# Stores of sixteen blocks across the borders of tiles, in a ring of four slots instead of eight

## The chip, the cores and the metric

The kernel runs on one core of one Trainium2 chip. The metric is the device time of a run in microseconds. Before the change three runs took 1335.71, 1335.85 and 1335.94 us, a median of 1335.85.

## The reference

The input x is float32 of shape (4096, 32, 64): 4096 samples, 32 fields, 64 numbers for each. W has a 64 x 64 matrix for each of the 496 pairs of fields i < j. The output is float32 of shape (4096, 496, 64):

```
xi = x[:, IDX_I, :]
xj = x[:, IDX_J, :]
out = jnp.einsum('bpd,ped->bpe', xi, W) * xj
```

So field i of each sample goes through the pair's matrix, and the result is multiplied by field j, element by element. The output is 520 MB; x is 34 MB and W 8 MB.

## The kernel before, in words

The batch is cut into 8 tiles of 512 samples. Everything is laid out with the 64 numbers of a field on 64 partitions, so that two fields, or two pairs, fill the 128, and the 512 samples of the tile lie along the row. The host permutes inputs and outputs accordingly, outside of the time. In SBUF stand all of W (`w_t`), one tile of x (`x_t`, 16 slabs of two fields) and a ring of slots for the output (`store_ring`, 128 KB a partition).

A *block* is the output of two pairs for one tile: 128 partitions by 512 samples, a row of 2 KB. A tile has 248 blocks, made in 128 *steps*. A step of form "two" (120 of them) makes two blocks: TensorE multiplies two matmuls into a PSUM slot of two banks (line 227), and VectorE multiplies that with a slab of x into the ring, 1024 numbers a partition (line 198). A step of form "inner" (8 of them) makes one block in two multiplications of half the partitions (line 194). There are four PSUM slots; `step_ready` tells VectorE that a step's products are there, and `step_done` tells everybody else that a step's blocks are in the ring.

The steps of a tile go by quads k = 0 to 7 of four fields. Quad k sends its fields to all later slabs, so the first quad has 30 steps that read slabs 2 to 15 in turn, and the last has two. x is loaded in 8 groups of two slabs, a quad each.

Five queues run side by side, and each is in program order:

- SyncE issues the stores (line 148). A store is eight blocks, a DMA of 2 MB with 16 KB rows. A tile has 31 stores, all eight tiles 248. SyncE waits on `step_done` for the step that ends the store's last block, and then issues. Each of the eight slots of the ring has a semaphore of its own, `stored`. At the end SyncE waits for all slots (line 151).
- ScalarE issues the loads: for tile 0 the groups of x (line 162) and the eight parts of W (line 157) in turn, and for the later tiles each group of x as soon as the last step of the tile before that reads it is done. Group 7 comes free with the last step of a tile, group 6 two steps earlier, group 5 eight.
- TensorE waits for its PSUM slot (`step_done` of four steps before), for the group of x that holds its senders, and in tile 0 for the part of W.
- VectorE waits for `stored` of a slot where a step begins a store that reuses one, for the groups of x as it comes to them (`x_loaded`; in a tile's first 30 steps it comes to all of them, to group 6 at the 11th step and to group 7 at the 13th), and for `step_ready` (line 190).
- The DMA engines serve the queue of the stores (q1) and that of the loads (q10).

Nothing is planned at run time; what sets the order is these waits. The wait of SyncE and the wait of VectorE on the ring are the places that the change touches.

Of the kernel before, what the change touches and what calls it, by code (L numbers as in the profile page):

```python
# [6 lines left out]
DIM = 64  # L7
P = 2 * DIM
PAIRS = FIELDS * (FIELDS - 1) // 2
COLS = 512  # L10
# [28 lines left out]
def block_pairs(step):  # L39

    if step[0] == "inner":
        k = step[1]
        return [((4 * k + 2, 4 * k + 3), (4 * k, 4 * k + 1))]
    return [tuple((i, j) for j in fields_of_slab(step[3])) for i in step[1:3]]
# [3 lines left out]
BLOCKS = len(BLOCK_PAIRS)  # L48
# [3 lines left out]
def pair_index(i, j):  # L52
    return i * (2 * FIELDS - i - 1) // 2 + j - i - 1


PAIR_ORDER = [pair_index(i, j) for pairs in BLOCK_PAIRS for i, j in pairs]
# [22 lines left out]
assert W_PAIRS == len(W_SIDES[1]) == PAIRS // 2  # L79
W_LOADS = 8  # L80
W_LOAD_PAIRS = W_PAIRS // W_LOADS
STORE_BLOCKS = 8
STORES = BLOCKS // STORE_BLOCKS
LOAD_SLABS = 2
LOADS = SLABS // LOAD_SLABS

# [1 line left out]
def field_interaction_kernel(nc: bass.Bass, x_dram: bass.AP, w_dram: bass.AP, out_dram: bass.AP):  # L88
    fp32 = mybir.dt.float32
    ALU = mybir.AluOpType  # L90

    TILES = x_dram.shape[0]
    N_STEPS = len(STEPS)
    BANKS = 2
    PSUM_SLOTS = 4
    STORE_SLOTS = 8

    first_block, n = [], 0
    for step in STEPS:
        first_block.append(n)  # L100
        n += len(block_pairs(step))

    def slabs_read(step):
        if step[0] == "inner":
            return {2 * step[1], 2 * step[1] + 1}
        return {step[3], step[1] // 2, step[2] // 2}

    load_free = [max(o for o, s in enumerate(STEPS) if any(m // LOAD_SLABS == g for m in slabs_read(s)))
                 for g in range(LOADS)]
    w_load_end = [max((max(w) + 2 - 1) // W_LOAD_PAIRS for w in W_WINDOWS[:o + 1]) for o in range(N_STEPS)]  # L110
    w_load_end = [min(e, W_LOADS - 1) for e in w_load_end]

    def store_slot(t, s):
        return (t * STORES + s) % STORE_SLOTS

    def stores_before(t, s):
        return (t * STORES + s) // STORE_SLOTS

    ctx = ExitStack()
    with ctx:  # L120
        def sem(name):
            return ctx.enter_context(nc.semaphore(name))

        w_t = ctx.enter_context(nc.sbuf_tensor("w_t", [P, W_PAIRS * DIM], fp32))
        x_t = ctx.enter_context(nc.sbuf_tensor("x_t", [P, SLABS, COLS], fp32))
        store_ring = ctx.enter_context(nc.sbuf_tensor("store_ring", [P, STORE_SLOTS * STORE_BLOCKS * COLS], fp32))
        products = ctx.enter_context(nc.psum_tensor("products", [P, PSUM_SLOTS, BANKS * COLS], fp32))

        x_loaded = [sem(f"x_loaded{g}") for g in range(LOADS)]
        w_loaded = [sem(f"w_loaded{c}") for c in range(W_LOADS)]  # L130
        step_ready = sem("step_ready")
        step_done = sem("step_done")
        stored = [sem(f"stored{s}") for s in range(STORE_SLOTS)]

        block = ctx.enter_context(nc.Block())

        def half(h):
            return slice(h * DIM, (h + 1) * DIM)

        @block.sync  # L140
        def _(sp):
            for t in range(TILES):
                for s in range(STORES):
                    slot = store_slot(t, s)
                    last = max(o for o in range(N_STEPS) if first_block[o] < (s + 1) * STORE_BLOCKS)
                    sp.wait_ge(step_done, t * N_STEPS + last + 1)
                    at = slot * STORE_BLOCKS * COLS
                    sp.dma_start(out_dram[t, s], store_ring[:, at:at + STORE_BLOCKS * COLS]) \
                        .then_inc(stored[slot], 16)
            for slot in range(STORE_SLOTS):  # L150
                sp.wait_ge(stored[slot], 16 * len(range(slot, TILES * STORES, STORE_SLOTS)))

        @block.scalar
        def _(act):
            def load_w(c):
                at = slice(c * W_LOAD_PAIRS * DIM, (c + 1) * W_LOAD_PAIRS * DIM)
                act.dma_start(w_t[:, at], w_dram[c]).then_inc(w_loaded[c], 16)

            def load_x(t, g):
                if t:  # L160
                    act.wait_ge(step_done, (t - 1) * N_STEPS + load_free[g] + 1)
                act.dma_start(x_t[:, g * LOAD_SLABS:(g + 1) * LOAD_SLABS, :].rearrange("p m b -> p (m b)"),  # L162
                              x_dram[t, g]).then_inc(x_loaded[g], 16)

            load_x(0, 0)
            load_x(0, 1)
            load_w(0)
            for g in range(2, LOADS):
                load_x(0, g)
                if g % 2:  # L170
                    load_w(g // 2)
            for c in range(LOADS // 2, W_LOADS):
                load_w(c)
            for t in range(1, TILES):
                for g in range(LOADS):
                    load_x(t, g)

        @block.vector
        def _(dve):
            for t in range(TILES):  # L180
                x_seen = 0
                for o, step in enumerate(STEPS):
                    slot = (t * N_STEPS + o) % PSUM_SLOTS
                    s, q = divmod(first_block[o], STORE_BLOCKS)
                    if q == 0 and stores_before(t, s):
                        dve.wait_ge(stored[store_slot(t, s)], 16 * stores_before(t, s))
                    while x_seen <= max(slabs_read(step)) // LOAD_SLABS:
                        dve.wait_ge(x_loaded[x_seen], 16 * (t + 1))
                        x_seen += 1
                    dve.wait_ge(step_ready, t * N_STEPS + o + 1)  # L190
                    at = (store_slot(t, s) * STORE_BLOCKS + q) * COLS
                    if step[0] == "inner":
                        for h, m in enumerate((2 * step[1] + 1, 2 * step[1])):
                            last = nc.vector.tensor_tensor(  # L194
                                store_ring[half(h), at:at + COLS], products[half(h), slot, h * COLS:(h + 1) * COLS],
                                x_t[half(h), m, :], ALU.mult)
                    else:
                        last = nc.vector.tensor_tensor(  # L198
                            store_ring[:, at:at + 2 * COLS].rearrange("p (q b) -> p q b", q=2),
                            products[:, slot, :].rearrange("p (q b) -> p q b", q=2),  # L200
                            x_t[:, step[3]:step[3] + 1, :].to_broadcast([P, 2, COLS]), ALU.mult)
                    last.then_inc(step_done, 1)

        @block.tensor
        def _(pe):
            for t in range(TILES):
                x_seen = w_seen = 0
                for o, step in enumerate(STEPS):
                    so_far = t * N_STEPS + o
                    slot = so_far % PSUM_SLOTS  # L210
                    if so_far >= PSUM_SLOTS:
                        pe.wait_ge(step_done, so_far - PSUM_SLOTS + 1)
                    if step[0] == "inner":
                        banks = (1, 0)
                        lower, upper = 4 * step[1], 4 * step[1] + 2
                    else:
                        banks = (0, 1)
                        lower, upper = step[1:3]
                    while x_seen <= max(lower, upper) // 2 // LOAD_SLABS:
                        pe.wait_ge(x_loaded[x_seen], 16 * (t + 1))  # L220
                        x_seen += 1
                    while t == 0 and w_seen <= w_load_end[o]:
                        pe.wait_ge(w_loaded[w_seen], 16)
                        w_seen += 1
                    for h, sender in enumerate((lower, upper)):
                        at = W_WINDOWS[o][h] * DIM
                        last = nc.tensor.matmul(products[:, slot, banks[h] * COLS:(banks[h] + 1) * COLS],  # L227
                                                w_t[half(h), at:at + P], x_t[half(h), sender // 2, :],
                                                start=True, stop=True)
                    last.then_inc(step_ready, 1)  # L230
# [32 lines left out]
```

## Time and profile before

| | |
|---|---|
| median of three runs | 1335.85 us |
| the profiled execution | 1335.42 us |
| its span, first to last instruction | 1333.6 us |
| mean granted clock of TensorE | 0.981 |
| DMA, mean over the span | 422 GB/s, 562.43 MB |
| written to HBM | 520.09 MB |
| store, issue to landing, median | 36.6 us |

The span leaves out 1.8 us of the execution. Packets of a queue are single rows that one of the 16 DMA engines moves; a queue's share is the time of its packets as a part of 16 engines' time, and where packets overlap a little the sum of the shares can pass 100%. A wait is put down to what came last.

### The profile page before, as it was taken

Reading aid. Unit: us, or ns where it says so; the run is one execution under the profiler, and the core shown is the slowest. Engines: PE = TensorE matmul, PEld = TensorE weight load, DVE = VectorE, ACT = ScalarE, POOL = GpSimd, SP = SyncE. Lnnn points to the kernel's source line nnn. Section 1 sums busy time; section 2 is a strip of 40 time slices with the busy share of each in tenths; the row PEclk is TensorE's granted clock in tenths of the full one; section 3 lists DMA queues with packets and bytes.
Section 4 is the critical chain, followed back from the end, with each engine's and each line's share of the span. In section 5 each row is a group of like instructions: output and inputs, shape, how many; then the busy total and the mean of one; then the engine's idle time right before and its main releaser. Section 6 shows DMA issues by size and latency. Waiting matters only on the chain.

```text
span 1333.6 us, 9978 instructions
## 1 busy us (share of the span) xinstructions
PE 1159.3 (87%) x4096; PEld 314.0 (24%) x4096; DVE 1190.8 (89%) x1088; POOL 0.2 (0%) x4
## 2 busy tenths in 40 slices
PE   7999889888898888988898888989889898899980
PEld 2222222222222222222222222222222222222220
DVE  6999989999898889999899998989989999899990
POOL 0000000000000000000000000000000000000000
PEclk9999999999999999999999999999999999999995
DMA  9999999999999999999999999999999999999995
GB/s 381 428 431 429 426 430 431 429 430 427 430 426 425 430 426 429 426 429 427 427 427 428 428 426 429 429 426 428 427 427 429 427 427 427 428 430 427 427 428 228
DMA packets 46126, 562.43 MB, mean 422 GB/s; under 512 B 5120, under 2 KB 5120, under 8 KB 14336
## 3 DMA queue, kind: packets, MB, share of 16 engines
q1 hardware_dynamic: 35712, 520.11, 91.6%
q10 hardware_dynamic: 10368, 41.69, 7.7%
q8 instruction: 32, 0.52, 0.1%
q14 instruction: 14, 0.11, 0.0%
HBM read 41.68 MB, written 520.09 MB: 421 GB/s over the span
## 4 chain that ended last, share of the span: by engine, by line
DMA 73%; DVE 20%; issue 4%; PE 0%; ACTq 0%; DVEq 0%
DMA out_laid<-store_ring 73%; DVE store_ring L198 18%; DVE store_ring L194 2%; DMA w_t<-in_w 1%; PE products L227 0%; ACTq L162 0%; DVEq L120 0%
## 5 line engine op out<-in xcount | busy, mean ns | idle before, releaser
L227 PE MATMUL products<-x_t,w_t 64*128 64x512 f32 x4096 | 1159.3, 645 | 137.4 <-DVE store_ring L198 105.0
L198 DVE TENSOR_TENSOR store_ring<-products,x_t 128x1024 f32<-128x1024 f32 x960 | 1105.0, 1217 | 105.5 <-DMA out_laid<-store_ring 93.1
L227 PEld LDWEIGHTS products<-x_t,w_t 64*128 64x128 f32 x4096 | 314.0, 186 | 981.8 <-DVE store_ring L198 893.9
L194 DVE TENSOR_TENSOR store_ring<-products,x_t 64x512 f32<-64x512 f32 x128 | 87.9, 687 | 4.3 <-DMA out_laid<-store_ring 2.4
L251 POOL MEMSET const-bfloat16-1.0<- 128x1 bf16 x1 | 0.1, 102 | 0.0
L251 POOL MEMSET const-uint8-127<- 128x1 uint8 x1 | 0.1, 101 | 0.0
L251 POOL MEMSET const-float32-0.0<- 128x1 f32 x1 | 0.1, 99 | 0.2 <-issue 0.2
L251 POOL MEMSET const-float32-1.0<- 128x1 f32 x1 | 0.1, 98 | 0.0
## 6 DMA issues: line engine op xcount, KB each, us to landing
out_laid<-store_ring SPq DMA_DIRECT2D x248, 2048.0 KB, 36.6
x_t<-in_x ACTq DMA_DIRECT2D x64, 512.0 KB, 11.1
w_t<-in_w ACTq DMA_DIRECT2D x8, 992.0 KB, 28.4
```

The lines of the kernel that those rows point to most:

```text
L194: last = nc.vector.tensor_tensor(store_ring[half(h), at:at + COLS], products[half(h), slot, h * COLS:(h + 1) * COLS], x_t[half(h), m, :], ...
L198: last = nc.vector.tensor_tensor(store_ring[:, at:at + 2 * COLS].rearrange("p (q b) -> p q b", q=2), products[:, slot, :].rearrange("p (q ...
L227: last = nc.tensor.matmul(products[:, slot, banks[h] * COLS:(banks[h] + 1) * COLS], w_t[half(h), at:at + P], x_t[half(h), sender // 2, :], ...
L251: nc = _bacc.Bacc("TRN2", target_bir_lowering=False, num_devices=1, dynamic_dma_scratch_size=1024)
```

## The change

A store is sixteen blocks instead of eight, and the ring has four slots instead of eight. 248 blocks are 15.5 such stores, so that stores are counted through all tiles, and every second tile ends in the middle of one. SyncE runs over 124 stores; it takes the step to wait for from the number of the last block (`steps_of_blocks`). VectorE takes the slot and the place in it from the number of the block over all tiles. The output tensor has the shape (124, 128, 16 x 512), rows of 32 KB, and the host's permutation after the run follows.

```diff
-STORE_BLOCKS = 8
-STORES = BLOCKS // STORE_BLOCKS
+STORE_BLOCKS = 16
...
-    STORE_SLOTS = 8
+    STORE_SLOTS = 4
+    STORES = out_dram.shape[0]
+    assert STORES * STORE_BLOCKS == TILES * BLOCKS
...
-    def store_slot(t, s):
-        return (t * STORES + s) % STORE_SLOTS
-
-    def stores_before(t, s):
-        return (t * STORES + s) // STORE_SLOTS
+    def steps_of_blocks(n):
+
+        t, last = divmod(n - 1, BLOCKS)
+        return t * N_STEPS + max(o for o in range(N_STEPS) if first_block[o] <= last) + 1
...
-            for t in range(TILES):
-                for s in range(STORES):
-                    slot = store_slot(t, s)
-                    last = max(o for o in range(N_STEPS) if first_block[o] < (s + 1) * STORE_BLOCKS)
-                    sp.wait_ge(step_done, t * N_STEPS + last + 1)
-                    at = slot * STORE_BLOCKS * COLS
-                    sp.dma_start(out_dram[t, s], store_ring[:, at:at + STORE_BLOCKS * COLS]) \
-                        .then_inc(stored[slot], 16)
+            for s in range(STORES):
+                slot = s % STORE_SLOTS
+                sp.wait_ge(step_done, steps_of_blocks((s + 1) * STORE_BLOCKS))
+                at = slot * STORE_BLOCKS * COLS
+                sp.dma_start(out_dram[s], store_ring[:, at:at + STORE_BLOCKS * COLS]).then_inc(stored[slot], 16)
             for slot in range(STORE_SLOTS):
-                sp.wait_ge(stored[slot], 16 * len(range(slot, TILES * STORES, STORE_SLOTS)))
+                sp.wait_ge(stored[slot], 16 * len(range(slot, STORES, STORE_SLOTS)))
...
-                    s, q = divmod(first_block[o], STORE_BLOCKS)
-                    if q == 0 and stores_before(t, s):
-                        dve.wait_ge(stored[store_slot(t, s)], 16 * stores_before(t, s))
+                    s, q = divmod(t * BLOCKS + first_block[o], STORE_BLOCKS)
+                    if q == 0 and s >= STORE_SLOTS:
+                        dve.wait_ge(stored[s % STORE_SLOTS], 16 * (s // STORE_SLOTS))
...
-                    at = (store_slot(t, s) * STORE_BLOCKS + q) * COLS
+                    at = (s % STORE_SLOTS * STORE_BLOCKS + q) * COLS
```

## Rows read from the trace of the kernel before

**Rows 1.** The page: span, busy engines; DMA queue, kind: packets, MB, share.

```profile
span 1333.6 us, 9978 instructions
...
PE 1159.3 (87%) x4096; PEld 314.0 (24%) x4096; DVE 1190.8 (89%) x1088; POOL 0.2 (0%) x4
...
q1 hardware_dynamic: 35712, 520.11, 91.6%
q10 hardware_dynamic: 10368, 41.69, 7.7%
q8 instruction: 32, 0.52, 0.1%
```

**Rows 2.** The page: the chain that ended last, shares of the span by engine.

```profile
DMA 73%; DVE 20%; issue 4%; PE 0%; ACTq 0%; DVEq 0%
```

**Rows 3.** Waits: engine, line, waited for: us in total, times, longest us.

```profile
DVE store_ring L198 <- DMA out_laid<-store_ring: 93.1, 163, 1.6
```

**Rows 4.** Windows of the end: us, busy time by engine, PEclk, DMA share, GB/s.

```profile
1300.00:1310.00 10.00, 0.00 (x0) 0.00 (x0) 0.60 (x1) 0.00 (x0) 0.50 1.01 429
1310.00:1314.00 4.00, 0.00 (x0) 0.00 (x0) 0.00 (x0) 0.00 (x0) 0.50 1.01 430
1314.00:1318.00 4.00, 0.00 (x0) 0.00 (x0) 0.00 (x0) 0.00 (x0) 0.50 0.63 270
...
1322.00:1326.00 4.00, 0.00 (x0) 0.00 (x0) 0.00 (x0) 0.00 (x0) 0.50 0.06 25
```

**Rows 5.** Line 148, stores issued from 1150 to 1300: issue to landing.

```profile
DMA to landing us min/median/max: 33.1/35.0/36.6
```

**Rows 6.** DMA in the window 1200 to 1300, stores alone.

```profile
DMA packets 2938, 42.71 MB, mean 427 GB/s; under 512 B 331, under 2 KB 331, under 8 KB 331
...
q1 hardware_dynamic: 2934, 42.65, 100.5%
```

**Rows 7.** DMA in the window 2.5 to 15.5, loads alone.

```profile
DMA packets 1159, 5.38 MB, mean 414 GB/s; under 512 B 127, under 2 KB 127, under 8 KB 1159
...
q10 hardware_dynamic: 1159, 5.38, 101.9%
```

**Rows 8.** DMA in the window 1321.20 to 1332.14, one engine left.

```profile
q1 hardware_dynamic: 20, 0.29, 6.3%
```

**Rows 9.** DMA in the windows 32 to 53 and 300 to 346, loads and stores.

```profile
DMA packets 837, 9.02 MB, mean 429 GB/s; under 512 B 96, under 2 KB 96, under 8 KB 466
...
q1 hardware_dynamic: 418, 6.06, 67.6%
q10 hardware_dynamic: 418, 2.94, 33.2%
...
DMA packets 1789, 19.70 MB, mean 428 GB/s; under 512 B 202, under 2 KB 202, under 8 KB 714
```

**Rows 10.** The window 18 to 20, and the loads' queue from 0 to 60.

```profile
18.00:20.00 2.00, 2.00 (x10) 0.68 (x8) 2.00 (x3) 0.00 (x0) 1.00 0.96 268
...
q10 hardware_dynamic: 2361, 12.56, 53.0%
```

**Rows 11.** Timeline of VectorE: start us, us, instructions [idle before <- releaser].

```profile
1175.19 4.62 DVE L198 TENSOR_TENSOR store_ring<-products,x_t 128x1024 f32<-128x1024 f32 x4 [0.32 <-DMA out_laid<-store_ring]
...
1242.52 21.64 DVE L198 TENSOR_TENSOR store_ring<-products,x_t 128x1024 f32<-128x1024 f32 x19
...
1277.83 2.80 DVE L194 TENSOR_TENSOR store_ring<-products,x_t 64x512 f32<-64x512 f32 x4
```

**Rows 12.** Line 162, loads of x: all, then those from 149 to 162.

```profile
DMA to landing us min/median/max: 3.6/11.1/21.7
...
L162 ACTq DMA_DIRECT2D x_t<-in_x x3: 334/334/365, 149.5 to 159.6; - x3
...
DMA to landing us min/median/max: 11.0/11.4/14.9
...
156.92 3.04 ACTq L162 DMA_DIRECT2D x_t<-in_x  x2
```

More of the change, by code:

```diff
@@ L254 @@
             for name, a in arrays.items()]
-    args.append(nc.dram_tensor("out_laid", (tiles, STORES, P, STORE_BLOCKS * COLS),
+    args.append(nc.dram_tensor("out_laid", (tiles * BLOCKS // STORE_BLOCKS, P, STORE_BLOCKS * COLS),
                                _mybir.dt.from_np(_np.dtype("float32")), kind="ExternalOutput").ap())
@@ L258 @@
     r = _run(nc, [arrays], core_ids=[0])
-    laid = _np.asarray(r.results[0]["out_laid"]).reshape(tiles, STORES, 2, DIM, STORE_BLOCKS, COLS)
+    laid = _np.asarray(r.results[0]["out_laid"]).reshape(-1, 2, DIM, STORE_BLOCKS, COLS) \
+        .transpose(0, 3, 1, 2, 4).reshape(tiles, PAIRS, DIM, COLS)
     out = _np.empty((batch, PAIRS, DIM), laid.dtype)
-    out[:, PAIR_ORDER, :] = laid.transpose(0, 5, 1, 4, 2, 3).reshape(batch, PAIRS, DIM)
+    out[:, PAIR_ORDER, :] = laid.transpose(0, 3, 1, 2).reshape(batch, PAIRS, DIM)
     return out
```

## The prediction

> **What bounds the kernel now.** I read the head of the page first, for the shares. VectorE is busy 89% of the span and TensorE 87%, but the packets of the three queues take 91.6 + 7.7 + 0.1 = 99.4% of 16 engines' span [rows 1]. Then the chain of waits: 73% of the path that ended last is the transfer out of store_ring [rows 2]. Then the waits: VectorE stood 93.1 us, 163 times, for a store to free a slot [rows 3]. So the 16 DMA engines have something to do nearly all the time, and the kernel ends when the slowest of them has done its share.
>
> The windows of the end show that it is one engine. VectorE ends before 1301. All 16 engines work until 1314 (430 GB/s), then the share falls to 0.63, and from 1322 on it is 0.06, one engine in sixteen [rows 4]. That engine ends some 12 us after the others. So a stall of the others costs nothing as long as it is shorter than their lead; what counts is the work of the last engine, and whether it ever runs dry. In the kernel before it doesn't: a store lands 35.0 us after its issue in the last stretch [rows 5], seven stores' time.
>
> **What the change removes: packets.** Bytes and engines stay. A store is 144 packets now (35712 / 248), 9 on each engine: 8 rows of 16 KB and one small one that counts the semaphore up [rows 1]. With 124 stores of 32 KB rows an engine has 992 row packets instead of 1984 and 124 fewer small ones, 1116 packets less. What is a packet worth beside its bytes? No row shows a 32 KB packet, so I bound it.
> - Stores alone, 1200 to 1300: 2938 packets and 42.71 MB in 100 us on 16 engines, 1600 engine-us [rows 6]. Loads alone, 2.5 to 15.5: 1159 packets and 5.38 MB in 208 engine-us [rows 7]. Two equations, a packets plus b MB: a = 8.2 ns a packet, b = 36.9 us a MB. By this 1116 packets are 9.2 us an engine.
> - The same from the packets' own times instead of the clock on the wall: stores 1.005 x 1600 us over 2603 rows is 618 ns each, loads 1.019 x 208 over 1032 rows of 5213 B is 205 ns (the small ones' time laid on the rows); the line through both meets zero bytes at 13 ns. That is too much, since the shares of over 100% say that packets overlap, by some 3 ns each.
> - The last engine alone, 1321.20 to 1332.14, cut at a packet's start on either side: 18 rows and 2 small ones in 10.94 us, 608 ns a row [rows 8]. With 36.9 us a MB the bytes would be 604.6 ns: 3 ns are left.
> - Loads and stores mixed, 32 to 53: 837 packets and 9.02 MB in 336 engine-us, and 300 to 346: 1789 packets and 19.70 MB in 736 [rows 9]. By the equations these would have taken 340 and 742. There more packets cost nothing at all.
> So the price lies between nothing and 10 ns. I take 5, between the lone engine's 3 (the row nearest to what sets the end) and the 8 of the two pure stretches: 1116 x 5 ns = 5.6 us off the last engine.
>
> The Trainium skill (DMA: Bandwidth & Descriptors, section Why small descriptors are slow) gives a fixed overhead of about 3 cycles a packet inside an engine; at the 850 MHz of the same page that is an estimated 3.5 ns, and by it alone the sum would be 3.9 us in place of 5.6. The rows allow either.
>
> **Instructions.** 124 issues on SyncE go, and about as many separate waits of VectorE for a slot (the diff has 120 slot waits where there are 240). The instruction queue moved 0.52 MB in 32 packets for 9978 instructions [rows 1]: 250 fewer are less than one packet. I count 0.2 us.
>
> **What it moves: the first store.** It needs 8 steps instead of 4, so the first issue comes 4 x 1.14 = 4.6 us later. That costs nothing, because the loads of tile 0 fill the engines meanwhile: their queue moved 12.56 MB in the first 60 us, 29 us of DMA at 427 GB/s, and the engines' share is 0.96 even in the dip to 268 GB/s where the first store meets the loads [rows 10]. That dip should be seen again, later by as much. If that cover failed, it would cost these 4.6 us once.
>
> **What it coarsens: the slots.** The ring holds the same bytes, but VectorE gets back half as many, twice as large. VectorE needs 1.14 us for a step (19 in 21.64) and 4.62 for the four of a store; the restart after a slot wait is 0.32 [rows 11]. The slowest engine does a store in 4.95 us (35.0 + 4.62 is 8 stores). Now, when a slot comes free, seven stores are still queued, 34.7 us, and the new one reaches the engines 4.62 + 0.32 + 2.3 us later (2.3 is the shortest load's 3.6 us to landing [rows 12] less its own eight packets). After: three stores of 9.9 are 29.7 us, and the new one comes after 9.1 + 0.32 + 2.3 = 11.7. The cushion shrinks from 27 to 18 us, and is still not nothing. The end gains or loses nothing: the last engine has a queue until its last packet either way.
>
> **What it makes late: x at the borders of tiles.** From 32 to 53 both queues sent 418 packets each [rows 9]: an engine takes one packet from each in turn. So a load's 8 packets wait for 8 store packets. These take 0.618 us now and 1.22 after, so a load lands 4.9 us later, about 16 us after its issue where it is 11.0 now, and takes (0.16 + 1.22) x 8 = 11.1 us of its ring where it took 6.2. The last three groups of a tile are loaded at 149.5, 156.9 and 159.6 [rows 12]; 159.6 is the border, and VectorE wants group 6 ten steps after it and group 7 twelve. After, on the same clock, they land at 165.4, 176.5 and 187.6. VectorE wants group 6 at 171.0 (waits 5.5 us) and group 7 at 178.8 (waits 8.8): about 14 us of wait at each of 7 borders, which is not in the profile now. It is hidden as long as it stays under the cushion of 18 us. VectorE has the time to catch up: a tile is 120 x 1.14 + 8 x 1.40 = 148 us of its work [rows 11], and an eighth of 1333.6, 167 us, of the DMA's. If the cover were gone, each of these us would cost one, seven times over.
>
> **Sum.** The profiled execution took 1335.42 us, 0.43 under the median shown. 1335.42 - 5.6 - 0.2 = 1329.6; on the median's footing 1330.0.
>
> **The rivals.**
> A. A packet has no price of its own; bytes set the rate. For it: the mixed stretches. Against it: the pure ones, where small packets ran at 414 GB/s and large at 427. Only the instructions go: 1335.6.
> B. The rows are cut into 16 KB packets on the way, and only 124 small ones an engine go. For it: no row shows a packet of over 16 KB. Against it: none shows a row cut, from 4 to 16 KB. At 5 ns, 0.6 + 0.2 us: 1335.0.
> C. The borders run the last engine dry. The place is VectorE's wait for x group 7, and it decides from 18 us of wait on, 4 more than I count. For it: the computed 14 are near, and three loads queue behind each other. Against it: in the loads' turn by turn nothing is left to grow, and the last engine, with the deepest queue, has the cushion whole. Three us beyond the point are 21 us, less 5.8: 1351.
> D. The contention of the 16 engines is by packet too, and halves. For it: the engine alone ran 608 ns a row, all together 1600 us over 2603 rows, 615. Gain 992 x 5 to 10 ns on top: about 1322.
> E. Rows 32 KB apart in HBM are slower to write than rows 16 KB apart. No row shows another pitch; a loss of 1% on the stores' 91.6% is 12 us, less 5.8: 1342. The Trainium skill (same page, section Latency and other measured facts) measured copies slowing down at row pitches that are large powers of two, little at 512 KiB and by half at 4 MiB; by this rule 32 KB would still be clear of it.
>
> **How the numbers follow.** Forecast (3 to 11 us gained) 0.62, A 0.18, B 0.04, C 0.08, D 0.05, E 0.03. A change under 0.2% (2.7 us) can't be told from none. Faster: forecast, D and the top of A, 0.70. Within: A and B, 0.20. Slower: C and E less their mildest cases, 0.10. The range runs from 10 ns a packet (1324.5) to no price at all (1335.9); that leaves out C, E, most of D.
>
> **What would show it.** The store queue: 124 x 144 = 17856 packets, 520.11 MB (B: over 33000). Stores alone: over 428 GB/s, 430 by the forecast. VectorE's waits: x loads at 7 borders, up to 14 us each, new; x loads landing at 16 us in the median and 28 at most. The last window with one engine working, ending some 6 us earlier. The DMA share at 9 tenths throughout; a slice under 9 at the borders would be C. Wrong if the time is over 1335.9 or under 1324.5, or if the gain comes without fewer packets.

## The result, and the profile after

Five runs of the changed kernel took 1329.42 to 1329.81 us, median 1329.75, beside 1335.83 for the kernel before (five runs). The ratio is 0.9954, 95% interval 0.9943 to 0.9964: 6.1 us or 0.46% faster, where 5.8 was forecast. The profiled execution took 1329.43 us, its span 1327.6.

The page of the kernel after, its head, the DMA queues, the chain and the issues (the rows of before are [rows 1, 2]):

```profile
span 1327.6 us, 9742 instructions
PE 1166.0 (88%) x4096; PEld 323.9 (24%) x4096; DVE 1178.0 (89%) x1088; POOL 0.2 (0%) x4
...
q1 hardware_dynamic: 17856, 520.10, 91.2%
q10 hardware_dynamic: 10368, 41.69, 7.8%
q8 instruction: 32, 0.52, 0.1%
...
DVE 58%; DMA 31%; issue 9%; PE 1%; ACTq 0%; DVEq 0%
...
out_laid<-store_ring SPq DMA_DIRECT2D x124, 4096.0 KB, 27.7
x_t<-in_x ACTq DMA_DIRECT2D x64, 512.0 KB, 15.6
```

The store queue has exactly 124 x 144 packets, so a 32 KB row is one packet. The packets of the stores take 91.2% of a shorter span: 1210.8 us an engine on the average, where it was 91.6% of 1333.6, 1221.6. A load of x lands after 15.6 us in the median (11.1 before). The chain of waits has changed its face: VectorE has 58% of it. That is not a new bound, as the waits and the end show.

VectorE's waits after (engine, line, waited for: us in total, times, longest), where before it had 93.1 us for stores [rows 3]:

```profile
DVE store_ring L195 <- DMA x_t<-in_x: 50.0, 10, 9.6
DVE store_ring L195 <- issue: 37.4, 4, 10.3
DVE store_ring L195 <- DMA out_laid<-store_ring: 25.0, 23, 2.0
DVE store_ring L195 <- PE products L224: 10.3, 1, 10.3
```

87 us of wait for x are new, and 68 of the 93.1 us of wait for stores are gone. The 37.4 under "issue" are waits for x too, each of the four behind a load of x at a border: the timeline of VectorE at the first border shows one of them, behind the last step of tile 0 at 164.

```profile
162.82 5.75 DVE L195 TENSOR_TENSOR store_ring<-products,x_t 128x1024 f32<-128x1024 f32 x5
168.86 6.88 DVE L195 TENSOR_TENSOR store_ring<-products,x_t 128x1024 f32<-128x1024 f32 x6 [0.29 <-DMA out_laid<-store_ring]
179.24 2.36 DVE L195 TENSOR_TENSOR store_ring<-products,x_t 128x1024 f32<-128x1024 f32 x2 [3.51 <-DMA x_t<-in_x]
190.24 15.93 DVE L195 TENSOR_TENSOR store_ring<-products,x_t 128x1024 f32<-128x1024 f32 x14 [8.64 <-issue]
```

Group 6 is waited for 3.5 us, then come the two steps that need no more than it, then group 7 for 8.6 us. The loads of x issued from 140 to 166 landed after 15.2, 16.9 and 26.1 us (shortest, median, longest):

```profile
DMA to landing us min/median/max: 15.2/16.9/26.1
```

26.1 us after its issue at 164.1 is 190.2, where VectorE goes on.

The windows of the end of the kernel after (us, busy time by engine, PEclk, DMA share, GB/s; before: [rows 4]):

```profile
1300.00:1304.00 4.00, 0.01 (x2) 0.00 (x0) 3.85 (x5) 0.00 (x0) 1.00 1.01 434
...
1308.00:1316.00 8.00, 0.00 (x0) 0.00 (x0) 0.00 (x0) 0.00 (x0) 0.50 1.05 451
1316.00:1318.00 2.00, 0.00 (x0) 0.00 (x0) 0.00 (x0) 0.00 (x0) 0.50 0.27 115
...
1322.00:1326.00 4.00, 0.00 (x0) 0.00 (x0) 0.00 (x0) 0.00 (x0) 0.50 0.06 25
```

There is still one engine that works alone at the end, until about 1327 now and until about 1333 before. The others stop between 1317 and 1319, where before they had stopped between 1314 and 1320. So the last engine gained the 6 us, and the others as good as nothing. They had less to do too, but they stood idle at the late borders, here the one at 1160:

```profile
1160.00:1170.00 10.00, 3.16 (x8) 0.63 (x4) 0.45 (x1) 0.00 (x0) 0.50 1.05 450
1170.00:1180.00 10.00, 8.41 (x30) 3.43 (x32) 9.69 (x9) 0.00 (x0) 0.75 0.90 387
```

From 1160 to 1170 VectorE worked 0.45 us, and ten us later the DMA's share falls to 0.90. What an engine that is ahead loses there comes out of its lead. TensorE, which works 3.16 us in the first of these windows, has a granted clock of 0.50 there (1.2 GHz) and 0.75 in the next. VectorE does not lose by it: its 17 steps from 1170.31 on take 19.32 us, the usual 1.14 each.

### The profile page after: what moved, and what is told of

It reads as the page before. It is cut to its first block, busy times and chain, and to the rows that moved or that the text cites. A ratio compares the mean times of both kernels' runs of the same rounds, so it can differ in the third digit from the quotient of the medians.

```text
span 1327.6 us, 9742 instructions
## 1 busy us (share of the span) xinstructions
PE 1166.0 (88%) x4096; PEld 323.9 (24%) x4096; DVE 1178.0 (89%) x1088; POOL 0.2 (0%) x4
## 3 DMA queue, kind: packets, MB, share of 16 engines
q1 hardware_dynamic: 17856, 520.10, 91.2%
## 4 chain that ended last, share of the span: by engine, by line
DVE 58%; DMA 31%; issue 9%; PE 1%; ACTq 0%; DVEq 0%
DVE store_ring L195 53%; DMA out_laid<-store_ring 19%; DMA x_t<-in_x 12%; DVE store_ring L191 5%; PE products L224 1%; DMA w_t<-in_w 0%; ACTq L159 0%; DVEq L120 0%
## 5 line engine op out<-in xcount | busy, mean ns | idle before, releaser
L195 DVE TENSOR_TENSOR store_ring<-products,x_t 128x1024 f32<-128x1024 f32 x960 | 1092.8, 1212 | 124.1 <-DMA x_t<-in_x 50.0
L224 PEld LDWEIGHTS products<-x_t,w_t 64*128 64x128 f32 x4096 | 323.9, 190 | 975.3 <-DVE store_ring L195 872.2
## 6 DMA issues: line engine op xcount, KB each, us to landing
x_t<-in_x ACTq DMA_DIRECT2D x64, 512.0 KB, 15.6
```

The lines of the kernel that those rows point to most:

```text
L195: last = nc.vector.tensor_tensor(store_ring[:, at:at + 2 * COLS].rearrange("p (q b) -> p q b", q=2), products[:, slot, :].rearrange("p (q ...
```

## The experiments

The theory was that the last engine's work sets the end, that each packet costs it about 5 ns beside its bytes, and that the waits at the borders are hidden by the queue that it still has. The rivals were that fewer and coarser stores and slots make the gain whatever their rows, that bytes alone count, and that the borders are on the path. Each time is a median, with the ratio to the kernel before on the same chip.

**Rows of 16 KB in stores of 4 MB.** Everything as after but the size of the packets:

```diff
-                sp.dma_start(out_dram[s], store_ring[:, at:at + STORE_BLOCKS * COLS]).then_inc(stored[slot], 16)
+                sp.dma_start(out_dram[s].rearrange("h p c -> p h c"),
+                             store_ring[:, at:at + STORE_BLOCKS * COLS].rearrange("p (h c) -> p h c", h=2)) \
+                    .then_inc(stored[slot], 16)
```

> The kernel after, but each 32 KB row of a store goes to two places in HBM, 16 KB each: 124 stores, four slots, VectorE and SyncE as after, but 16 row packets and one small one on each engine and store. If the packets make the gain (5 ns each): only the 124 small ones an engine and the instructions are saved, 0.6 + 0.2 us under before, 1335.0; x loads land after 11 us again and the borders show no wait. If fewer and larger stores or slots as such make it (half the issues, half the slot waits): as after, 1329.8. If large rows help by more than the packets' count: over 1336.

1331.97 us, ratio 0.9972 (0.9962 to 0.9983): neither. By this the large rows are worth 2.2 us of the 6.1, and 3.9 are there without them, 3.1 more than expected. The borders behave as forecast: the waits for x are gone and VectorE waits for stores alone, so that the new waits come of the long packets and not of the coarse slots.

```profile
q1 hardware_dynamic: 33728, 520.10, 91.8%
...
DVE store_ring L197 <- DMA out_laid<-store_ring: 100.9, 86, 3.0
DVE store_ring L197 <- PE products L226: 12.1, 3, 11.2
```

The stores' packets take 91.8% of 1330.2, 1221.1 us an engine on the average, as before (1221.6). Only the last engine is done earlier.

**Slots of 4 MB in two stores.** This has the slots of after and the stores of before; the edit is shown against the run above:

```diff
-                sp.dma_start(out_dram[s].rearrange("h p c -> p h c"),
-                             store_ring[:, at:at + STORE_BLOCKS * COLS].rearrange("p (h c) -> p h c", h=2)) \
-                    .then_inc(stored[slot], 16)
+                for h in range(2):
+                    sp.dma_start(out_dram[s, h],
+                                 store_ring[:, at + h * STORE_BLOCKS // 2 * COLS:at + (h + 1) * STORE_BLOCKS // 2 * COLS]) \
+                        .then_inc(stored[slot], 16)
...
-                        dve.wait_ge(stored[s % STORE_SLOTS], 16 * (s // STORE_SLOTS))
+                        dve.wait_ge(stored[s % STORE_SLOTS], 32 * (s // STORE_SLOTS))
```

> Slots as after (four of sixteen blocks), but each slot leaves as two stores of eight blocks, issued one behind the other: 248 stores of 2 MB with 16 KB rows, the packets and the order in HBM of the kernel before. Stores of 4 MB in 16 KB rows had gained 3.9 us where 0.8 was expected; here the number of stores and of small packets is the old one. If that 3.9 comes with the number of stores (31 ns for each small packet and issue on the last engine): as before, 1335.8. If it comes with the coarser slots (all engines refilled in larger steps): 1332.0. If half and half: 1334.

1335.01 us, ratio 0.9993 (0.9983 to 1.0002): no difference from before that can be told. So it isn't the slots. From here to the kernel with 16 KB rows in 124 stores are 3.0 us, and two things change on the way: the number of stores, and the order of an engine's rows (that kernel goes back and forth between two places 2 MB apart in HBM). If it is the number, a store's small packet and its issue cost the last engine 25 ns, and not 5. The engine that is alone at the end shows neither: with the rows in two places it takes 9.72 us (1319.55 to 1329.27) for 16 rows and 2 small packets, 607 ns a row, as before.

```profile
q1 hardware_dynamic: 18, 0.26, 6.3%
```

So the 3.0 us come from the time when other engines work too. A kernel with rows cut in two in place would have told number and order apart; it was not run, and this stays open.

**Stores of four blocks, 8 KB rows.** The other way, with `STORE_BLOCKS = 4` and `STORE_SLOTS = 16`.

> The kernel after with stores of four blocks (8 KB rows, 496 stores, sixteen slots): an engine has 3968 row packets and 496 small ones, 2232 more than before. At 5 ns a packet 11.2 us over before, 1347; at the 8 ns of the two pure stretches 1354; if bytes alone set the rate, 1336 to 1337 (496 more instructions). The lone engine at the end shows the price directly: 8 KB rows every 306 ns if it is 5 ns, 301 if it is nothing.

1348.25 us, ratio 1.0092 (1.0077 to 1.0107): 12.4 us over before, 5.6 ns for each of the 2232 packets more. Bytes alone are out. The lone engine at the end gives the price without the others. These are the store queue in windows cut at a packet's start on either side: 8 rows of 8 KB in 2.45 us (1343.42 to 1345.87), 5 rows of 32 KB in 6.05 us (1319.44 to 1325.49) of the kernel after:

```profile
q1 hardware_dynamic: 8, 0.07, 6.3%
```

```profile
q1 hardware_dynamic: 5, 0.16, 6.3%
```

306 ns, 608 ns [rows 8] and 1210 ns. Doubling 8 KB adds 301 or 302, doubling 16 KB adds 602; so bytes take 602 ns for 16 KB and each packet 4 to 5 ns on top.

**Loads of x four and ten steps late.** The wait for x at each border is lengthened:

```diff
-                    act.wait_ge(step_done, (t - 1) * N_STEPS + load_free[g] + 1)
+                    act.wait_ge(step_done, (t - 1) * N_STEPS + load_free[g] + 1 + 4)
```

> The kernel after, but every load of x for the next tile waits for four more steps, so that x comes some 4.5 us later at each of the 7 borders. VectorE's wait at a border goes from 12 to some 16 us. If the cushion of 18 us covers the borders: 1329.8, within 1 us. If waits at the borders are on the path in part already: up to 7 x 4.5 us more, 1361.

> The same with ten more steps, 11 us: VectorE's wait at a border becomes some 23 us, 5 more than the cushion of 18. If the cushion is what hides the wait, the last engine runs dry at each border: 7 x 5 us or more, since VectorE with 148 + 23 us of a tile is now over the 165 us that the DMA needs and can't catch up either: 1365 to 1385. If the borders don't matter to the end at all (the DMA finds other work): 1330.

Four steps: 1346.5 us, ratio 1.0077 (1.0062 to 1.0092), 16.7 over the kernel after, where nothing was expected. Ten steps: 1358.2 us, ratio 1.0164 (1.0149 to 1.0179), 28.4 over it. The waits of VectorE with four steps:

```profile
DVE store_ring L195 <- DMA x_t<-in_x: 93.9, 14, 9.9
...
DVE store_ring L195 <- issue: 39.3, 7, 8.7
```

That is 133 us, 19.0 a border. With ten steps it is 20.8 a border:

```profile
DVE store_ring L195 <- DMA x_t<-in_x: 110.8, 14, 9.6
DVE store_ring L195 <- issue: 35.1, 4, 8.9
```

Between the two are 1.8 us a border, 12.7 over seven, and the times differ by 11.7: here each us of wait costs about one. Going back from there at that rate, 16.7 us are used up at 19.0 - 16.7 / 7 = 16.6 us a border. That is VectorE's spare time at a border, worked out from the times. It can be counted as well. Its own work is 8 x 148 = 1184 us; its first product comes at 11 us, and with four steps late it ends at 1328.9, 15.8 us ahead of the end of that span (1344.7), which the last store takes. Of the 1327.6 us of the kernel after this leaves 117, or 16.7 at each of seven borders. Beyond that VectorE can't catch up before the next border what it lost at the last, each border finds a shorter queue, and VectorE sets the time. The trace with four steps late bears this out. Its first two borders have 17.8 and 19.1 us of wait, and by the semaphore increments the stores behind them are done no more than 0.7 us later than in the kernel after, so the queue still covers these waits. Behind the third border they are some 3 us late, behind the fourth 5, behind the last 17. At the end no engine is left alone: the DMA share is 0.31 from 1342 to 1343 us, and nothing starts after that. The kernel after, at 12.5 a border, is 4 us short of that limit.

**More instructions.** On GpSimd, which is idle:

```diff
+        @block.gpsimd
+        def _(pool):
+            for n in range(2 * TILES * N_STEPS):
+                pool.wait_ge(step_done, n // 2 + 1)
```

> The kernel after and 2048 more instructions, waits on GpSimd for steps that are done one after another, two a step; they compute nothing and nobody waits for GpSimd before the end. Their 131 KB are 8 more packets of the instruction queue (16 KB, 0.9 us each), spread over the run. If the engine that ends last is last because the instruction packets run on it: 3 to 7 us more, 1333 to 1337, and its lag behind the others at the end grows from 8 us by as much. If they run elsewhere or fit in between: 1329.8.

1331.91 us, ratio 0.9968 (0.9957 to 0.998): 2.2 us more than after. The trace has 1025 instructions more, not 2048, all of them from 653 us on, and another instruction queue than the one named brings them, in 9 packets more than after (12, 0.10 MB):

```profile
q14 instruction: 21, 0.16, 0.0%
```

So 0.24 us for each packet of 8 KB. The run is longer by this much although no other engine waits for GpSimd, and the stores fall behind those of the kernel after only in the second half, where these instructions run: until 640 us they are done within 0.8 us of the same times.

How the last engine pays for them is not shown. The semaphore increments in the traces tell when it is done with each store: from 1180 to 1300 us every 9.83 to 9.93 us in the kernel after, and here every 9.86 to 10.00. Three instruction packets of 16 KB, of 0.88 to 0.96 us each, fall into that stretch in both, one of 8 KB, of 0.31 us, in the kernel after and three here. None shows as a step of its size; the delay grows little by little, from 1.6 to 2.1 us. So there the last engine took no instruction packet, and the rival that it is last because these run on it finds no support. What makes it last stays open.

**x in larger rows.** `LOAD_SLABS = 4` and 8 in place of 2, with all else as after.

> The kernel after with x loaded in 4 groups of four slabs (8 KB rows) in place of 8 of two: 256 row packets and 32 small ones fewer on each engine, at 4.7 ns 1.4 us: 1328.4. VectorE's wait at a border goes from 12 to some 6 us, since only one load comes late there. Its first product is some 2 us later, hidden by the loads. If the price of a packet is only paid in the stores: 1329.8. If the later start counts: 1332.

> The kernel after with x loaded in 2 groups of eight slabs (16 KB rows): 384 row packets and 48 small ones fewer an engine, 2.0 us: 1327.7. The first product is some 5 us later, hidden. The second group comes free at the border, lands some 20 us after it and is wanted after 6 steps: 13 us of wait at each border, 148 + 13 is still under the 164 of the DMA. If VectorE's slack is overrun: as with x four steps late, 1340 or more.

Four slabs: 1327.87 us, ratio 0.9937 (0.9921 to 0.9954), 1.9 under after. Eight: 1327.35 us, ratio 0.9932 (0.9918 to 0.9947), 2.4 under after, the fastest kernel of this study. Packets have their price in the loads too: 288 fewer bring 1.9 us and 432 fewer 2.4. The waits for x with four slabs, 5.9 us a border, and with eight:

```profile
DVE store_ring L195 <- DMA x_t<-in_x: 41.1, 8, 7.1
...
DVE store_ring L195 <- DMA x_t<-in_x: 90.9, 7, 13.8
```

The 13.0 a border with eight are as expected and still under the 16.7 that VectorE can spare. With four slabs VectorE waits least for x, and the other engines are done earliest: from 1310 to 1314 the share is that of one or two, and the last one ends 12 us after the last but one (8 in the kernel after, 12 before):

```profile
1300.00:1310.00 10.00, 0.00 (x0) 0.00 (x0) 0.00 (x0) 0.00 (x0) 0.50 0.94 403
1310.00:1314.00 4.00, 0.00 (x0) 0.00 (x0) 0.00 (x0) 0.00 (x0) 0.50 0.11 49
1314.00:1318.00 4.00, 0.00 (x0) 0.00 (x0) 0.00 (x0) 0.00 (x0) 0.50 0.08 33
```

## Why the prediction came out

**The sum.** 5.8 us were forecast and 6.1 measured. The sum is the price of a store's nine packets on the last engine, taken as 45 ns. Four pairs of kernels have the same 8 rows to 1 small packet, and give it: 6.1 us over 124 stores is 49 ns, 12.4 over 248 is 50, 1.9 over 32 loads is 59 and 2.4 over 48 is 50. On the lone engine 8 x 4.9 ns and 6 ns for one small packet are some 45.

**The terms of it.** The prediction had 992 rows at 5.0 us and 124 small packets at 0.6, one price for all 1116. The runs do not bear this split out: cutting the rows again gave back 2.2 us, joining stores without larger rows brought 3.0, and the coarser slots 0.8, which is within the noise. If the 3.0 come of the number of stores, the one price is the step that failed, with 2 ns for a row packet (2.2 us over 992) and 25 for a store, and the sum came right by luck, because the errors cancel. If they come of the order of the rows, the one price may stand, since it was the cut kernel's order that helped. Which of the two it is stays open, as said above. On the lone engine the one price holds: a row is 4.9 ns and a small packet 6 (16 KB rows start 607 ns apart in the trace, and 613 where a small packet lies between).

The Trainium skill (DMA: Bandwidth & Descriptors, section Why small descriptors are slow) has about 3 cycles a packet, an estimated 3.5 ns; the lone engine's 4 to 5 ns are of that size, and the measured ones decide. By the page alone the gain would have been 4.1 us with the instructions, 2 less than it was.

**Instructions.** Forecast at 0.2 us for 250 fewer; 236 went. By the price that the added ones had, 0.24 us for 8 KB, their 15 KB are an estimated 0.45.

**The first store.** Right: the dip where it meets the loads is at 22 to 24 us instead of 18 to 20, with 312 GB/s in place of 268 [rows 10], and nothing is lost there: the DMA share is 1.13.

**The borders.** Right in the mechanism, and near in size: groups 6 and 7 waited for 3.5 + 8.6 us at the first border (forecast 5.5 + 8.8), 12.5 on the average over seven (forecast 14), loads landing after 15.6 us and 26 at the border (forecast 16 and 28). The longest was over the forecast: 28.6 at a later border, and 36.3 for one load issued at 44.6 us. That the borders cost the last engine nothing was right too. The limit named for it, 18 us of queue, was the wrong one of two: VectorE's spare time binds first, at 16.7 us a border, as the late loads show. The prediction had VectorE's 148 us of a tile beside the DMA's 167, left out the start and the last store's time, and used the rest only to say that VectorE can catch up. The same slip made the text for four steps late expect no loss: it counted 16 us of wait where 19.0 came.

**The rivals.** A (bytes alone) fell with the stores of four blocks, B (rows cut) by the count of packets. C (the borders) is real, 4 us of wait away. D (contention by the packet as well) is not shown. The stores' packets went from 1221.6 to 1210.8 us on the average engine, some 10 ns for each of the 992 after 1 us for the small ones. But the times of packets overlap by some 4 ns: on the lone engine 16 KB rows start 607 ns apart and take 611, and 32 KB rows 1209 and 1213. By these times the lone engine's price is 9 ns (2 x 611 - 1213), so that 1 ns or so is left for contention. E (rows 32 KB apart) shows nothing: stores alone from 1200 to 1300 ran at 431 GB/s, 427 before [rows 6].

```profile
DMA packets 1480, 43.15 MB, mean 431 GB/s; under 512 B 161, under 2 KB 161, under 8 KB 161
```

The Trainium skill (same page, section Latency and other measured facts) has copies slowing down at pitches of large powers of two from far larger ones on; the trace agrees that 32 KB is none of them.

## What to carry to other kernels

When the DMA engines are busy throughout, look at the last windows: if one engine works alone there, it is its own count of packets and bytes that pays, and a gain of the others buys nothing. Count DMAs with their rows, at some 50 ns beside the bytes for eight rows and a small packet on the engine that ends last, and merge them in stores and loads alike. Before making packets longer, work out what the loads that take turns with them will wait, and hold that against the time that the engine behind them has left in the whole period, not only against the queue that covers a single wait.

## What was not expected of the hardware

In the kernels before and after one DMA engine of sixteen works alone for the last 8 to 12 us. It doesn't lose them at one place: in the trace of the kernel before, the last of a store's semaphore increments comes 0.4 us behind the median one at 29 us, 8 at 505 and 14 at 1299. 1025 instructions that nobody waits for lengthened the run by 2.2 us. Half as many stores, with 16 KB rows as before but each engine's rows in two places, brought 3.0 us, though an engine alone shows no gain from the order and 6 ns for a small packet. And a wait for x is partly put down to "issue" in the waits, so that four of them, 37.4 us, had to be found in the timeline.
